# Recommendation forward pass: pair products in two halves with a layer 1 step between them, shared gather moved to the even block's first group

## The chip, the core and the metric

The kernel runs on one core of one Trainium2 chip. The metric is the device time of one execution in microseconds (us); lower is better. TensorE is called PE, VectorE DVE, ScalarE ACT, GpSimd POOL.

## The reference

A DLRM forward pass in float32 for a batch of 512 samples: a bottom network on the 13 dense features, one row out of each of 26 embedding tables, all pairwise dot products of the 27 vectors, and a top network.

```
x = relu(x @ bot_w0.T + b0); x = relu(x @ bot_w1.T + b1); x = relu(x @ bot_w2.T + b2)   # 13 -> 512 -> 256 -> 128
ly = emb_W[t][idx[t]]                            # 26 tables x 12500 rows x 128
T = concat([x, ly])                              # (512, 27, 128)
Z = einsum('bid,bjd->bij', T, T)[:, LI, LJ]      # 351 pairs
z = relu(concat([x, Z]) @ top_w0.T + b)          # 479 -> 1024
z = relu(z @ top_w1.T + b)                       # 1024 -> 1024
p = sigmoid(z @ top_w2.T + b)                    # 1024 -> 1
```

## The kernel before, in words

After the bottom network the batch is worked through in 16 blocks (`BLOCKS`) of 32 samples, numbered 0 to 15 below. A pair of blocks, one even and one odd, needs 13 gathers: six columns of 128 rows for each block (four tables by 32 samples each), and one column that both share (the last two tables, 64 samples). POOL issues the 104 gathers one after another (L221); they depend on nothing that PE does, since every gathered row has its own place in `rows`. What PE does for block m, in the order that is written out by hand in the `tensor` function:

- first group of transposes (L388, `embeddings(m, 0)`): four gathered columns into PSUM bank `em0`, copied to `vecs` by ACT (L236);
- second group (`embeddings(m, 1)`): the block's other two columns into bank `em1`, copied by DVE (L335). In block 0 and in the odd blocks from 1 to 13 it also holds the shared column of a pair (for the odd ones, of the next pair), which DVE copies at L347, and DVE copies the `x` column at L348;
- the pair products (L466): 32 small matmuls, which the trace shows as 64, from `vecs` into bank `zb`; ACT copies them as one piece of 208 columns to `zs` (L262). In block 15 alone the products go in two halves, `zb` copied by ACT and `spare` by DVE (L352);
- rearrangement of the pairs into `rr` (L483), which waits for `zs`; DVE transposes `rr` to `r` (L358);
- top layer 0: the `x` part (L417) and then twelve matmuls with `r` (L495; the trace shows 24), which wait for `r`. ACT takes the result to `h0` (L268), DVE transposes it to `h0_t` (L365);
- top layer 1 of the block before (L406): eight steps of four matmuls (eight in the trace), dealt out between the parts above, so that PE has work while ACT and DVE answer. The tuple `HELD = (2, 4, 6, 7, 8)` says up to which step it has come before the second transposes, before the products, before the rearrangement, before the layer 0 matmuls, and before the next block's first transposes. `HELD_LAST` does the same for blocks 14 and 15, and `MIDDLE` says where the last gathered column's own transpose (L393) falls in block 15.

Each engine runs its own instructions in order, and semaphores carry the waits across. In block 14 the tuple is `(3, 5, 7, 7, 8)`: no layer 1 step stands between rearrangement and layer 0.

Of the kernel before, what the change touches and what calls it, by code (L numbers as in the profile page):

```python
# [42 lines left out]
HELD = (2, 4, 6, 7, 8)  # L43
HELD_LAST = ((3, 5, 7, 7, 8), (2, 4, 6, 7, 8))
MIDDLE = 3


def program(nc, idx, bot_first, bot_biases, bot_rest, top_w0x_t, top_w0z_t, top_w1_t, top_rest, emb, out):
    with ExitStack() as ctx:
# [102 lines left out]
        def shared_pairs(m):  # L152
            return [0] if m == 0 else [(m + 1) // 2] if m % 2 == 1 and m < BLOCKS - 1 else []
# [4 lines left out]
        def cols_of(m, h):  # L158
            pair, b = divmod(m, 2)
            first = pair * GP + b * FULL  # L160
            own = list(range(first, first + H0G) if h == 0 else range(first + H0G, first + FULL))
            return own + [p * GP + 2 * FULL for p in shared_pairs(m) if h == 1]
# [12 lines left out]
        def shared_src():  # L175
            a = (FULL - H0G) * P
            return em[1][:, a:a + P].rearrange("p (t v) -> p v t", t=REST)
# [48 lines left out]
        def _(act):  # L226
# [27 lines left out]
            for m in range(BLOCKS):  # L254
                groups = GB if m < BLOCKS - 1 else ZH
                if m < BLOCKS - 1:
                    act.wait_ge(z_mm, m + 1)
                else:
                    act.wait_ge(zh_mm, 1)
# [12 lines left out]
                if m < BLOCKS - 1:  # L272
                    embeddings(m + 1)
# [7 lines left out]
        def _(dve):  # L281
# [45 lines left out]

            for m in range(BLOCKS):
                dve.wait_ge(em_mm, 2 * m + 2)
                if m == 0:  # L330
                    dve.wait_ge(cleared, 1)
# [10 lines left out]
                for p in shared_pairs(m):  # L342
                    if p == 0:
                        dve.wait_ge(bot_act, 4)
                    if p > 1:
                        dve.wait_ge(z_mm, 2 * p - 2)
                    nc.vector.tensor_copy(shared_dst(2 * p), shared_src())  # L347
                    nc.vector.tensor_copy(vecs[:, samples(2 * p, 2), 0], x_t[:, 2 * p * Q:(2 * p + 2) * Q]).then_inc(pair_dve, 1)  # L348
                if m == BLOCKS - 1:
                    dve.wait_ge(z_mm, m + 1)  # L350
                    dve.wait_ge(ra_mm, m)
                    nc.vector.tensor_copy(zs[:, 1:NF, ZH:GB].rearrange("p f g -> p g f"),  # L352
                                          spare[:, ZH * TABLES:GB * TABLES].rearrange("p (g f) -> p g f", f=TABLES))\
                        .then_inc(zh_dve, 1)
# [24 lines left out]
        def _(pe):  # L379
            def embeddings(m, h):  # L380
                cols = [c for c in cols_of(m, h) if c != LAST]
                pe.wait_ge(row_in[2 * m + h], 16 * len(cols))
                if m > 0:
                    pe.wait_ge((em_act, em_dve)[h], m)
                    if h == 1 and shared_pairs(m - 1):
                        pe.wait_ge(pair_dve, m // 2 + 1)
                for j, c in enumerate(cols):
                    last = nc.tensor.transpose(em[h][:, j * P:(j + 1) * P], rows[:, c, :], ident[:, :])  # L388
                last.then_inc(em_mm, 1)
# [5 lines left out]
            def layer1(m, first, end):  # L395
# [12 lines left out]
                if end == HC:  # L408
                    last.then_inc(l1_mm, 1)

# [36 lines left out]
            for m in range(BLOCKS):  # L447
# [14 lines left out]
                for g in range(GB):  # L462
                    for s in range(S):
                        v = vecs[:, m % BUFS * Q + s * GB + g, :]
                        to = spare if m == BLOCKS - 1 and g >= ZH else zb
                        last = nc.tensor.matmul(to[s * Q:(s + 1) * Q, g * TABLES:(g + 1) * TABLES], v, v[:, 1:NF],  # L466
                                                start=True, stop=True)
                    if m == BLOCKS - 1 and g == ZH - 1:
                        last.then_inc(zh_mm, 1)
                last.then_inc(z_mm, 1)  # L470

                layer1(m - 1, held[1], held[2])

                pe.wait_ge(z_act, m + 1)
                if m == BLOCKS - 1:
                    pe.wait_ge(zh_dve, 1)
# [11 lines left out]
                layer1(m - 1, held[2], held[3])  # L488
# [9 lines left out]
                layer1(m - 1, held[3], held[4])  # L498
# [79 lines left out]
```

## Time and profile before

| what | us |
| --- | --- |
| median of 3 runs | 151.44 |
| lowest and highest run | 151.3 and 154.05 |
| the profiled execution's own time | 151.53 |
| span of its trace | 149.7 |
| PE busy | 139.4 (93%) |
| POOL busy | 100.7 (67%) |
| DVE busy | 39.3 (26%) |
| ACT busy | 29.5 (20%) |

The profile is one execution. Its span runs from the first to the last record, and 1.83 us of the execution's time lie around it. The ends of matmuls are modelled, so distances between the starts of matmuls are the surer measure, and they are used below. TensorE's granted clock is full in all of the span.

### The profile page before, as it was taken

How to read it: one execution, taken by the hardware profiler on the slowest of the kernel's cores; microseconds unless marked ns; L12 is line 12 of the kernel's file. 1: busy time of each engine (PE TensorE's matmuls, PEld its weight loads, DVE VectorE, ACT ScalarE, POOL GpSimd, SP SyncE). 2: the span in 40 equal slices, each digit the busy share in tenths (PEclk: the TensorE clock that was granted, in tenths of full speed). 3: DMA queues.
4: the chain of work that ended last, by engine and by line, in shares of the span. 5: the costliest groups of instructions: out<-in, count | busy, mean ns of one | idle time of the engine just before them, and what ended most of it. 6: DMA issues, size and time to landing. Idle time of an engine off the chain costs nothing.

```text
span 149.7 us, 6750 instructions
## 1 busy us (share of the span) xinstructions
PE 139.4 (93%) x3100; PEld 79.5 (53%) x3100; DVE 39.3 (26%) x137; ACT 29.5 (20%) x57; POOL 100.7 (67%) x118
## 2 busy tenths in 40 slices
PE   5799958999999999997999999999999879999993
PEld 1234434656565656564555556564646445654682
DVE  3520222231323132310504050403231220404140
ACT  2211132121212121210212121212121202121010
POOL 6777777777777777777777777777777777750000
PEclk9999999999999999999999999999999999999999
DMA  3999996222222222222221222222222222220000
GB/s 72 399 394 393 398 403 219 58 58 54 55 59 55 55 59 56 54 56 56 55 57 55 58 55 57 56 58 54 57 50 56 58 53 57 59 54 3 7 4 1
DMA packets 4932, 14.65 MB, mean 98 GB/s; under 512 B 2164, under 2 KB 2164, under 8 KB 4264
## 3 DMA queue, kind: packets, MB, share of 16 engines
q0 software_dynamic: 3328, 6.82, 17.9%
q1 hardware_dynamic: 1236, 6.68, 11.5%
q10 hardware_dynamic: 340, 0.73, 1.3%
q8 instruction: 24, 0.39, 1.1%
q14 instruction: 4, 0.03, 0.1%
HBM read 14.22 MB, written 0.00 MB: 95 GB/s over the span
## 4 chain that ended last, share of the span: by engine, by line
POOL 58%; issue 19%; PE 17%; DMA 4%; DVE 1%; ACT 0%; DVEq 0%; ACTq 0%
POOL rows L221 58%; PE l L406 7%; PE l L495 3%; DMA rows<-in_emb,idx_all 2%; PE em L388 2%; DMA idx_raw<-in_idx 1%; PE l L516 1%; PE em L516 1%; PE zb L466 1%; PE l L417 1%; PE rr L483 0%; ACT h L268 0%; DVE junk L375 0%; PE spare L466 0%; DVE idx_cut L286 0%
## 5 line engine op out<-in xcount | busy, mean ns | idle before, releaser
L221 POOL DMA_INDIRECT rows<-in_emb,idx_all x104 | 98.4, 946 | 31.9 <-issue 31.4
L406 PE MATMUL l<-w,h_t 128*32 128x256 f32 x960 | 68.1, 383 | 0.4 <-DVE h_t L365 0.4
L406 PEld LDWEIGHTS l<-w,h_t 128*32 128x32 f32 x960 | 28.2, 109 | 18.0 <-DVE h_t L365 3.4
L495 PE MATMUL l<-w0z,r 128*32 128x256 f32 x384 | 24.7, 380 | 0.7 <-issue 0.6
L388 PE MATMUL em<-ident,rows 128*128 128x128 f32 x103 | 18.1, 289 | 1.1 <-DMA rows<-in_emb,idx_all 1.0
L388 PEld LDWEIGHTS em<-ident,rows 128*128 128x128 f32 x103 | 10.9, 140 | 14.7 <-issue 11.3
L495 PEld LDWEIGHTS l<-w0z,r 128*32 128x32 f32 x384 | 12.5, 110 | 10.3 <-issue 1.6
L262 ACT ACTIVATE zs<-zb 128x208 f32<-128x208 f32 (+1 forms) x16 | 8.7, 543 | 43.0 <-PE zb L466 37.4
L365 DVE STREAM_TRANSPOSE h_t<-h 128x256 f32<-128x256 f32 x15 | 6.7, 445 | 36.1 <-PE l L406 31.7
L466 PEld LDWEIGHTS zb<-vecs 128*32 128x32 f32 x992 | 13.2, 110 | 5.0 <-issue 2.0
L466 PE MATMUL zb<-vecs 128*32 128x26 f32 x992 | 13.8, 193 | 1.3 <-DVE vecs L348 1.1
L358 DVE STREAM_TRANSPOSE r<-rr 128x128 f32<-128x128 f32 x16 | 5.1, 317 | 36.2 <-PE rr L483 36.2
L268 ACT ACTIVATE h<-l 128x256 f32<-128x256 f32 x15 | 5.8, 383 | 43.8 <-PE l L495 43.8
L236 ACT ACTIVATE vecs<-em 128x512 f32<-128x512 f32 x16 | 10.1, 634 | 13.2 <-PE em L388 13.2
L417 PE MATMUL l<-w0x,x_t 128*32 128x256 f32 x128 | 10.8, 386 | 1.0 <-issue 0.9
L335 DVE COPY vecs<-em 128x256 f32<-128x256 f32 x15 | 6.4, 426 | 15.2 <-PE em L388 15.2
L483 PEld LDWEIGHTS rr<-ident,zs 128*24 128x24 f32 x320 | 5.8, 102 | 5.3 <-ACT zs L262 5.2
L436 PE MATMUL l<-bx,bot_c 128*128 128x512 f32 x16 | 8.2, 673 | 0.0
L483 PE MATMUL rr<-ident,zs 128*24 128x4 f32 (+7 forms) x320 | 7.0, 209 | 0.8 <-ACT zs L262 0.6
L325 DVE SCALAR_TENSOR_TENSOR junk<-h,rest 128x256 f32<-128x256 f32 x15 | 6.4, 426 | 0.5
L436 PEld LDWEIGHTS l<-bx,bot_c 128*128 128x128 f32 x16 | 3.5, 224 | 5.3 <-issue 4.1
L323 DVE TENSOR_TENSOR h<-l,rest 128x256 f32<-128x256 f32 x15 | 5.8, 385 | 0.0
(73 smaller groups left out, 52.8 us busy)
## 6 DMA issues: line engine op xcount, KB each, us to landing
w<-in_top_w_t SPq DMA_DIRECT2D x4, 1024.0 KB, 14.8
rows<-in_emb,idx_all POOLq DMA_INDIRECT x104, 3.0
w0z<-in_top_w0z_t SPq DMA_DIRECT2D x1, 1536.0 KB, 9.7
bot_c<-in_bot_rest ACTq DMA_DIRECT2D x1, 640.0 KB, 6.2
w0x<-in_top_w0x_t SPq DMA_DIRECT2D x1, 512.0 KB, 4.2
rest<-in_top_rest SPq DMA_DIRECT2D x1, 256.5 KB
bot_a<-in_bot_first ACTq DMA_DIRECT2D x2, 32.5 KB
bot_a<-in_bot_first SPq DMA_DIRECT2D x2, 32.5 KB
```

Source lines behind the costliest of these rows:

```text
L221: nc.gpsimd.indirect_dma_start(rows[:, c, :], None, emb, bass.IndirectOffsetOnAxis(idx_all[:, c:c + 1], 0))\
L236: nc.scalar.activation(em_dst(m, 0), em_src(0), ACT.Copy).then_inc(em_act, 1)
L262: nc.scalar.activation(zs[:, 1:NF, 0:groups].rearrange("p f g -> p g f"), zb[:, 0:groups * TABLES].rearrange("p (g f) -> p g f", f=TABLES) ...
L325: nc.vector.scalar_tensor_tensor(junk[:, :], h1[:, :], 0.0, w2_row, ALU.max, ALU.mult, accum_out=dots[:, m:m + 1]).then_inc(dots_done, 1)
L365: nc.vector.transpose(h0_to, h0[:, :]).then_inc(h0_dve, 1)
L388: last = nc.tensor.transpose(em[h][:, j * P:(j + 1) * P], rows[:, c, :], ident[:, :])
L406: last = nc.tensor.matmul(l1[m % 2][n * Q:(n + 1) * Q, 0:NJ], h0_t[m % 2][:, at, :], w1[:, at, n * NJ:(n + 1) * NJ], start=(at == 0), stop ...
L417: nc.tensor.matmul(l0[j * Q:(j + 1) * Q, 0:NJ], x_t[:, m * Q:(m + 1) * Q], w0x[:, j * NJ:(j + 1) * NJ], start=True, stop=False)
L436: last = nc.tensor.matmul(b[:, :], bw1[:, c, i * P:(i + 1) * P], bx0[:, c, :], start=(c == 0), stop=(c == C0 - 1))
L466: last = nc.tensor.matmul(to[s * Q:(s + 1) * Q, g * TABLES:(g + 1) * TABLES], v, v[:, 1:NF], start=True, stop=True)
L483: last = nc.tensor.matmul(out_a[:, :, at:at + end - first], zs[:, FC * k:FC * (k + 1), :], ident_s[:, :, first:end], start=True, stop=True)
L495: last = nc.tensor.matmul(l0[j * Q:(j + 1) * Q, 0:NJ], r[:, c, :, :], w0z[:, c, j * NJ:(j + 1) * NJ], start=False, stop=(c == FC - 1))
```

## The change

1. The 32 pair products of every block are issued as two halves of 16. The first goes to bank `zb` and is copied by ACT (104 columns), the second to bank `spare` and is copied by DVE (104 columns). Between them stands a piece of layer 1.
2. `HELD` has one entry more, for the place between the halves, and becomes `(2, 4, 5, 6, 6, 8)`: steps before the second transposes, before the first half, before the second half, before the rearrangement, before the layer 0 matmuls (none between this and the one before), before the next block's first transposes (two). `HELD_LAST` and `MIDDLE` change too.
3. The shared column is gathered as the last of the even block's first group, no longer in the odd block ahead of it (or in block 0's second group). It is transposed behind the first group's four, into columns 128 to 255 of bank `rr`, and DVE copies it, and then `x`, ahead of the second group's columns.

```
-HELD = (2, 4, 6, 7, 8)
-HELD_LAST = ((3, 5, 7, 7, 8), (2, 4, 6, 7, 8))
-MIDDLE = 3
+HELD = (2, 4, 5, 6, 6, 8)
+HELD_LAST = ((2, 4, 5, 6, 6, 8), (3, 5, 5, 6, 7, 8))
+MIDDLE = 4
...
         def shared_pairs(m):
-            return [0] if m == 0 else [(m + 1) // 2] if m % 2 == 1 and m < BLOCKS - 1 else []
+            return [m // 2] if m % 2 == 0 else []
...
-            return own + [p * GP + 2 * FULL for p in shared_pairs(m) if h == 1]
+            return own + [p * GP + 2 * FULL for p in shared_pairs(m) if h == 0]
...
-                nc.scalar.activation(zs[:, 1:NF, 0:groups].rearrange("p f g -> p g f"),
-                                     zb[:, 0:groups * TABLES].rearrange("p (g f) -> p g f", f=TABLES), ACT.Copy).then_inc(z_act, 1)
+                nc.scalar.activation(zs[:, 1:NF, 0:ZH].rearrange("p f g -> p g f"),
+                                     zb[:, 0:ZH * TABLES].rearrange("p (g f) -> p g f", f=TABLES), ACT.Copy).then_inc(z_act, 1)
...
+                if m % 2 == 0:
+                    dve.wait_ge(em_mm, 2 * m + 1)
+                    pair_columns(m // 2)
+                    if m > 0:
+                        pair_x(m // 2).then_inc(pair_dve, 1)
                 dve.wait_ge(em_mm, 2 * m + 2)
...
+                dve.wait_ge(z_mm, m + 1)
+                if m > 0:
                     dve.wait_ge(ra_mm, m)
-                    nc.vector.tensor_copy(zs[:, 1:NF, ZH:GB].rearrange("p f g -> p g f"),
+                nc.vector.tensor_copy(zs[:, 1:NF, ZH:GB].rearrange("p f g -> p g f"),
...
+                products(m, zb, 0, ZH).then_inc(zh_mm, 1)
                 layer1(m - 1, held[1], held[2])
+                if m > 0:
+                    pe.wait_ge(zh_dve, m)
+                products(m, spare, ZH, GB).then_inc(z_mm, 1)
+                layer1(m - 1, held[2], held[3])
 
                 pe.wait_ge(z_act, m + 1)
-                if m == BLOCKS - 1:
-                    pe.wait_ge(zh_dve, 1)
+                pe.wait_ge(zh_dve, m + 1)
```

Two places of PE's order show what moves. The first is one even block in the middle (block 2, with layer 1 of block 1 in `l11`). Before, from its first transposes on:

```order
L388 MATMUL em0<-ident,rows 128x128 x4
L406 MATMUL l11<-w1,h0_t1 32x256 x8
L388 MATMUL em1<-ident,rows 128x128 x2
L406 MATMUL l11<-w1,h0_t1 32x256 x8
L466 MATMUL zb<-vecs 32x26 x32
L406 MATMUL l11<-w1,h0_t1 32x256 x8
L483 MATMUL rr<-ident,zs 24x4x26
...
L417 MATMUL l0<-w0x,x_t 32x256 x4
L406 MATMUL l11<-w1,h0_t1 32x256 x4
L495 MATMUL l0<-w0z,r 32x256 x12
L406 MATMUL l11<-w1,h0_t1 32x256 x4
```

The same block after, its shared column being the fifth transpose:

```order
L399 MATMUL em0<-ident,rows 128x128 x4
L399 MATMUL rr<-ident,rows 128x128
L417 MATMUL l11<-w1,h0_t1 32x256 x8
L399 MATMUL em1<-ident,rows 128x128 x2
L417 MATMUL l11<-w1,h0_t1 32x256 x8
L426 MATMUL zb<-vecs 32x26 x16
L417 MATMUL l11<-w1,h0_t1 32x256 x4
L426 MATMUL spare<-vecs 32x26 x16
L417 MATMUL l11<-w1,h0_t1 32x256 x4
L496 MATMUL rr<-ident,zs 24x4x26
...
L436 MATMUL l0<-w0x,x_t 32x256 x4
L508 MATMUL l0<-w0z,r 32x256 x12
L417 MATMUL l11<-w1,h0_t1 32x256 x8
```

One of the two layer 1 steps that stood behind the products now stands between their halves, and the step that stood between rearrangement and layer 0 now stands behind layer 0. The second place is DVE's order in the same block. Before, from the copy of the second group's columns to the end of the block:

```order
L335 COPY vecs<-em 128x32x8
L358 STREAM_TRANSPOSE r<-rr 128x4x4x8
L365 STREAM_TRANSPOSE h_t<-h 128x256
L323 TENSOR_TENSOR h<-l,rest 128x256
L325 SCALAR_TENSOR_TENSOR junk,dots<-h,rest 128x256
```

After, with the copies of the shared column and of `x` in front:

```order
L328 COPY vecs<-rr 128x64x2
L333 COPY vecs<-x_t 128x64
L345 COPY vecs<-em 128x32x8
L357 COPY zs<-spare 128x4x26
L363 STREAM_TRANSPOSE r<-rr 128x4x4x8
L370 STREAM_TRANSPOSE h_t<-h 128x256
L318 TENSOR_TENSOR h<-l,rest 128x256
L320 SCALAR_TENSOR_TENSOR junk,dots<-h,rest 128x256
```

DVE takes one more copy in every block, between the copy of the columns and the transpose of `rr`.

## Rows read from the trace of the kernel before

**Rows 1.** The page: busy time of each engine, share, instructions
```profile
PE 139.4 (93%) x3100; PEld 79.5 (53%) x3100; DVE 39.3 (26%) x137; ACT 29.5 (20%) x57; POOL 100.7 (67%) x118
```
**Rows 2.** The page: the chain that ended last, shares by engine
```profile
POOL 58%; issue 19%; PE 17%; DMA 4%; DVE 1%; ACT 0%; DVEq 0%; ACTq 0%
```
**Rows 3.** Instructions on `rows`: ns min/median/max, first and last start, then landing time
```profile
L221 POOL DMA_INDIRECT rows<-in_emb,idx_all x104: 940/944/1107, 3.9 to 132.7; - x104
...
DMA to landing us min/median/max: 2.5/3.0/6.8
```
**Rows 4.** Timeline, block 2 (start us, us, engine line op, count [idle before <-releaser])
```profile
33.03 1.07 PE L406 MATMUL l<-w,h_t 128*32 128x256 f32 x16
34.03 0.44 PE L388 MATMUL em<-ident,rows 128*128 128x128 f32 x2
...
35.28 0.93 PE L466 MATMUL zb<-vecs 128*32 128x26 f32 x62
...
36.29 0.55 ACT L262 ACTIVATE zs<-zb 128x208 f32<-128x208 f32 x1 [2.58 <-PE zb L466]
...
36.91 0.43 PE L483 MATMUL rr<-ident,zs 128*24 128x104 f32 x18
...
37.61 0.61 PE L406 MATMUL l<-w,h_t 128*32 128x256 f32 x8
38.05 1.48 PE L495 MATMUL l<-w0z,r 128*32 128x256 f32 x24
...
39.88 0.66 PE L388 MATMUL em<-ident,rows 128*128 128x128 f32 x4
40.52 1.07 PE L406 MATMUL l<-w,h_t 128*32 128x256 f32 x16
```
**Rows 5.** Timeline of PE, waits for gathers in blocks 11 and 13
```profile
104.26 0.55 PE L388 MATMUL em<-ident,rows 128*128 128x128 f32 x3 [0.25 <-DMA rows<-in_emb,idx_all]
...
118.65 0.66 PE L388 MATMUL em<-ident,rows 128*128 128x128 f32 x4
119.25 1.07 PE L406 MATMUL l<-w,h_t 128*32 128x256 f32 x16
121.10 0.55 PE L388 MATMUL em<-ident,rows 128*128 128x128 f32 x3 [0.78 <-DMA rows<-in_emb,idx_all]
...
122.46 1.13 PE L466 MATMUL zb<-vecs 128*32 128x26 f32 x64
...
124.28 0.43 PE L483 MATMUL rr<-ident,zs 128*24 128x104 f32 x18
```
**Rows 6.** Timeline of PE, block 14
```profile
130.59 0.71 PE L466 MATMUL zb<-vecs 128*32 128x26 f32 x62
...
131.99 0.43 PE L483 MATMUL rr<-ident,zs 128*24 128x104 f32 x18
...
132.90 1.50 PE L495 MATMUL l<-w0z,r 128*32 128x256 f32 x24
...
134.91 0.64 PE L417 MATMUL l<-w0x,x_t 128*32 128x256 f32 x8
```
**Rows 7.** Timeline, block 15, whose products already go in halves
```profile
137.90 0.33 PE L393 MATMUL spare<-ident,rows 128*128 128x128 f32 x1
...
138.66 0.42 PE L466 MATMUL zb<-vecs 128*32 128x26 f32 x29
...
138.94 0.45 PE L466 MATMUL spare<-vecs 128*32 128x26 f32 x30
...
139.47 0.35 DVE L352 COPY zs<-spare 128x104 f32<-128x104 f32 x1 [0.92 <-PE spare L466]
...
140.09 0.43 PE L483 MATMUL rr<-ident,zs 128*24 128x104 f32 x18
```
**Rows 8.** Timeline of PE, block 0
```profile
20.37 0.91 PE L466 MATMUL zb<-vecs 128*32 128x26 f32 x64 [1.10 <-DVE vecs L348]
...
21.93 0.42 PE L483 MATMUL rr<-ident,zs 128*24 128x104 f32 x18 [0.65 <-ACT zs L262]
```

More of the change, by code:

```diff
@@ L175, in shared_src @@
         def shared_src():
-            a = (FULL - H0G) * P
-            return em[1][:, a:a + P].rearrange("p (t v) -> p v t", t=REST)
+            return rr[:, P:2 * P].rearrange("p (t v) -> p v t", t=REST)
         def shared_dst(m):
@@ L254, in _ @@
             for m in range(BLOCKS):
[L255 to L259, printed above, removed]
+                act.wait_ge(zh_mm, m + 1)
                 if m > 0:
                     act.wait_ge(ra_mm, m)
-                nc.scalar.activation(zs[:, 1:NF, 0:groups].rearrange("p f g -> p g f"),
-                                     zb[:, 0:groups * TABLES].rearrange("p (g f) -> p g f", f=TABLES), ACT.Copy).then_inc(z_act, 1)
+                nc.scalar.activation(zs[:, 1:NF, 0:ZH].rearrange("p f g -> p g f"),
+                                     zb[:, 0:ZH * TABLES].rearrange("p (g f) -> p g f", f=TABLES), ACT.Copy).then_inc(z_act, 1)
                 act.wait_ge(l0_mm, m + 1)
@@ L326, in dot, with pair_columns, pair_x @@
                                                accum_out=dots[:, m:m + 1]).then_inc(dots_done, 1)
-            for m in range(BLOCKS):
+            def pair_columns(p):
+                if p == 0:
+                    dve.wait_ge(cleared, 1)
+                if p > 1:
+                    dve.wait_ge(z_mm, 2 * p - 2)
+                return nc.vector.tensor_copy(shared_dst(2 * p), shared_src())
+            def pair_x(p):
+                if p == 0:
+                    dve.wait_ge(bot_act, 4)
+                return nc.vector.tensor_copy(vecs[:, samples(2 * p, 2), 0], x_t[:, 2 * p * Q:(2 * p + 2) * Q])
+            for m in range(BLOCKS):
+                if m % 2 == 0:
[3 more added lines that the diff above has]
+                        pair_x(m // 2).then_inc(pair_dve, 1)
                 dve.wait_ge(em_mm, 2 * m + 2)
-                if m == 0:
-                    dve.wait_ge(cleared, 1)
                 if m >= BUFS:
@@ L341, in _ @@
                                           spare[:, 0:P].rearrange("p (t u) -> p u t", u=Q)).then_inc(em_dve, 1)
[L342 to L348, printed above, removed]
-                if m == BLOCKS - 1:
-                    dve.wait_ge(z_mm, m + 1)
+                if m == 0:
+                    pair_x(0).then_inc(pair_dve, 1)
+                dve.wait_ge(z_mm, m + 1)
+                if m > 0:
                     dve.wait_ge(ra_mm, m)
-                    nc.vector.tensor_copy(zs[:, 1:NF, ZH:GB].rearrange("p f g -> p g f"),
-                                          spare[:, ZH * TABLES:GB * TABLES].rearrange("p (g f) -> p g f", f=TABLES))\
-                        .then_inc(zh_dve, 1)
+                nc.vector.tensor_copy(zs[:, 1:NF, ZH:GB].rearrange("p f g -> p g f"),
+                                      spare[:, ZH * TABLES:GB * TABLES].rearrange("p (g f) -> p g f", f=TABLES))\
+                    .then_inc(zh_dve, 1)
                 dve.wait_ge(ra_mm, m + 1)
@@ L384, in embeddings @@
                     pe.wait_ge((em_act, em_dve)[h], m)
-                    if h == 1 and shared_pairs(m - 1):
-                        pe.wait_ge(pair_dve, m // 2 + 1)
                 for j, c in enumerate(cols):
-                    last = nc.tensor.transpose(em[h][:, j * P:(j + 1) * P], rows[:, c, :], ident[:, :])
+                    if j == H0G:
+                        to = rr[:, P:2 * P]
+                        if m == 0:
+                            pe.wait_ge(rr_set, 1)
+                        else:
+                            pe.wait_ge(r_dve, m)
+                    else:
+                        to = em[h][:, j * P:(j + 1) * P]
+                    last = nc.tensor.transpose(to, rows[:, c, :], ident[:, :])
                 last.then_inc(em_mm, 1)
@@ L409, in layer1, with products @@
                     last.then_inc(l1_mm, 1)
+            def products(m, to, first, end):
+                for g in range(first, end):
+                    for s in range(S):
+                        v = vecs[:, m % BUFS * Q + s * GB + g, :]
+                        last = nc.tensor.matmul(to[s * Q:(s + 1) * Q, g * TABLES:(g + 1) * TABLES], v, v[:, 1:NF],
+                                                start=True, stop=True)
+                return last
             def x_part(m):
@@ L461, in _ @@
                     pe.wait_ge(z_act, m)
[L462 to L470, printed above, removed]
+                products(m, zb, 0, ZH).then_inc(zh_mm, 1)
                 layer1(m - 1, held[1], held[2])
+                if m > 0:
+                    pe.wait_ge(zh_dve, m)
+                products(m, spare, ZH, GB).then_inc(z_mm, 1)
+                layer1(m - 1, held[2], held[3])
                 pe.wait_ge(z_act, m + 1)
-                if m == BLOCKS - 1:
-                    pe.wait_ge(zh_dve, 1)
+                pe.wait_ge(zh_dve, m + 1)
                 if m == 0:
@@ L487, in _ @@
                     x_part(m)
-                layer1(m - 1, held[2], held[3])
+                layer1(m - 1, held[3], held[4])
                 if m == 0:
@@ L497, in _ @@
                 last.then_inc(l0_mm, 1)
-                layer1(m - 1, held[3], held[4])
+                layer1(m - 1, held[4], held[5])
                 if m < BLOCKS - 1:
```

## The prediction

> **What bounds the kernel now.** I read the busy shares first. PE is busy for 139.4 us of a span of 149.7 [rows 1], so only about 10 us are not PE's, and the change removes no matmul and adds none: it can only shift waits. The chain of waits seems to contradict this, for it puts 58% on POOL and 17% on PE [rows 2]. The reader should see that such a chain takes one path back from the end, and that a single late wait decides which. POOL issues 104 gathers from 3.9 to 132.7 us at one steady pace, (132.7 - 3.9) / 103 = 1.25 us each, and a gather lands about 3.0 us after its start [rows 3]. A pair of blocks takes 13 gathers, so POOL feeds a block per 6.5 x 1.25 = 8.13 us. I then read PE's timeline block by block. A regular block takes less: block 2 goes from step 0 of layer 1 at 33.03 to the same place of block 3 at 40.52, 7.49 us [rows 4]. PE begins late, behind the bottom network, and catches up by some 0.6 us per block, until from block 9 on it waits for gathers now and then: 0.25 us in block 11, 0.78 us in block 13 [rows 5]. These waits lie in the second transposes of odd blocks, which stand behind the shared column of the next pair. Behind block 13 it is PE-bound again: the last column's gather starts at 132.7 and should have landed at about 135.7, while PE comes to its transpose at 137.90 [rows 3, 7]. So two bounds run close together: PE's order of work decides nearly all of the time, and the gathers set a floor about 2.2 us below it.
>
> **What the change does on PE, block by block.** I cut a block at the starts of its parts; each distance holds PE work or a round trip to ACT or DVE, whichever is longer.
>
> *Products to rearrangement.* In block 2 this takes 36.91 - 35.28 = 1.63 us [rows 4]. Over blocks 2 to 13 (first 1.63, last 124.28 - 122.46 = 1.82 [rows 5], twelve blocks) the mean is 1.64. It is the round trip that ends last: ACT starts 1.01 us behind the first product, takes 0.55, and the rearrangement follows 0.07 later [rows 4], together 1.63, against two layer 1 steps of 0.44 each (from 37.61 to 38.05) [rows 4] behind the products. Block 15 shows the new form's pieces: the first half takes 138.94 - 138.66 = 0.28, DVE starts 139.47 - 138.94 = 0.53 behind the start of the second half and takes 0.35 [rows 7]. With one layer 1 step between the halves: 0.28 + 0.44 + 0.53 + 0.35 + 0.07 = 1.67. ACT's half is earlier and off the path (it has the layer 1 step and the second half on top). So +0.03 us: DVE's copy of half the columns is shorter than ACT's of all, but it starts one layer 1 step later, and the one step left behind it (0.44) covers less than its 0.25 + 0.35 + 0.07 of round trip.
>
> *Rearrangement to layer 0.* Before, 38.05 - 36.91 = 1.14 us with a layer 1 step in it [rows 4]. Block 14 already has none there: 132.90 - 131.99 = 0.91 [rows 6]. So -0.23: taking out a step of 0.44 gives only 0.23 back, since 0.21 of it was cover for DVE's transpose of `rr`, and is now waiting.
>
> *Layer 0 to the next transposes.* Before, 39.88 - 38.05 = 1.83 [rows 4]; the moved step makes it longer by all of its 0.43 to 0.44, since nothing waits here. I take +0.43.
>
> *First transposes to layer 1.* Before, 40.52 - 39.88 = 0.64 [rows 4], where layer 1 waits for `h0` to come back through ACT and DVE. In block 13 it is 119.25 - 118.65 = 0.60 [rows 5]. With two steps as cover it should be 0.60 at most: -0.04. The shared column's transpose only moves from the odd block's second group to the even block's first, so a pair has as many as before.
>
> A regular block so costs 0.03 - 0.23 + 0.43 - 0.04 = +0.19 us, and for the 13 blocks 1 to 13 that is +2.5 us.
>
> *Gather waits.* An odd block's second group needs one gather less, hence is ready 1.25 us earlier, and PE itself comes later. Block 13's wait (from 119.25 to 121.10 is 1.85, against 1.00 undisturbed in block 2 [rows 4, 5]) is worth 0.85, block 11's 0.25: -1.1. Late next would be the same group in block 14, whose gathers are neither earlier nor later than before and were not waited for.
>
> *Block 0.* It has no layer 1. The shared copy leaves the path ahead of its products, but `x` comes from ACT hardly earlier, and the one gain is the eviction in two parallel halves: products to rearrangement took 21.93 - 20.37 = 1.56 [rows 8], and without a step the new form's pieces give 0.28 + 0.53 + 0.35 + 0.07 = 1.23. The halves here stand back to back as before, so some of that may not come: -0.3 with the start.
>
> *Block 14.* Its products to rearrangement took 1.40 [rows 6], now 1.67; one step fewer stands ahead of the products (-0.43); behind layer 0 stand two steps instead of one, +0.43, of which 0.26 fills the present wait of the `x` part: from layer 0 at 132.90 to the `x` part at 134.91 are 2.01 [rows 6], against 1.83 + 0.43 - 0.11 = 2.15 then. Together 0.27 - 0.43 + 0.14 = 0.
>
> *Block 15.* The same copies as before; one step moves from behind the products to ahead of them (+0.44), and the rearrangement then comes 1.23 behind the first product instead of 140.09 - 138.66 = 1.43 [rows 7], so +0.2.
>
> Sum: 2.5 - 1.1 - 0.3 + 0 + 0.2 = +1.3 us. The profiled execution took 151.53 us, its span 149.7 and 1.83 around it, which doesn't change: 152.8. The median shown is 151.44, so the profiled one is as good as the median. Since the two smallest waits for gathers (blocks 9 and 12, about 0.1 each) also go, I say 152.6, 0.8% above the median.
>
> *Costs taken as nothing.* DVE has one copy more per block (0.35 [rows 7]), and it is busy for 26% of the span [rows 1]: what is queued behind it is the transpose of `rr`, which needs `rr` and so that copy anyway. The copies of the shared column and of `x` now stand ahead of the second group's copy, at a time when PE does layer 1 of 0.88 us; if they ran late, the products of every second block would be late with them. POOL has the same 104 gathers; only their order changes.
>
> **The unknown size: how long the products take.** The halves of block 15 take 0.28 each, 0.56 in all [rows 7]. In block 2 ACT starts 1.01 behind the first product, and with the 0.25 that DVE takes to start in block 15 the products there lasted 0.76 [rows 4, 7]. So PE loses about 0.2 us within an unbroken run of 128 loads and matmuls, in most blocks. My sum assumes that halves with layer 1 between them don't lose it. The bounds: 0.56 per block, as in block 15, or 0.76 as in block 2; I take the first, as the nearer row in form.
> The Trainium skill (TensorE: Matmul & The Clock Gate, the table at its top) says that TensorE's queue holds 64 instructions. A run of products is 64 weight loads and 64 matmuls in the trace, so it outruns such a queue, and a half (32 and 32) just fits. By this rule the loss goes, as in my sum; but if the loss belongs to the place in the stream and not to the run's length, the sum is 0.2 x 14 higher. The trace agrees only in block 15, whose halves came straight behind one another without the loss, which speaks against the rule as well as for it.
>
> **Rivals.**
> *A, the loss stays (slower).* Every block's products last 0.76 in sum, half of the loss in each half or all in the second. Then products to rearrangement is 1.87, a block costs +0.39, and the total is 152.6 + 0.2 x 14 = 155.4. For it: the loss is in most blocks before. Against: 0.44 of layer 1 gives PE's front end time to fill up. It decides for "slower" from 0.14 us per block.
> *B, the gathers' floor (faster, a little).* Products to rearrangement falls to the best row of before, 1.40 [rows 6], because DVE's copy starts or ends sooner than in block 15. Then a block costs 0.19 - 0.27 = -0.08, the sum is -2.4, and PE runs into the gathers: the last transpose can't come before about 135.8, 2.1 us sooner than 137.90. So 149.4, and no more than 1.4% below the median whatever PE gains. Against it: the round trip is pieced together from rows.
> *C, nothing moves.* The round trips were mostly covered and the moved steps cancel: 151.5. For it: all terms are 0.2 us and less, and modelled ends could be wrong by as much.
>
> **How the numbers follow.** My forecast 0.5, A 0.2, B 0.13, C 0.17. The forecast's neighbourhood reaches from 151.6 to 153.8. The range takes in C, most of B and most of the way to A: 150.2 to 155.0. A difference of 2% (3 us) is about what a measurement of this kernel can tell from no change: faster by that is all but shut out by the floor, 0.04; slower is most of A and the edge of the forecast, 0.2; within 2% 0.76.
>
> **What the profile after would show.** Right: rearrangement to layer 0 at 0.91 in all blocks instead of 1.14; PE idle ahead of layer 0 waiting for DVE's `r`; no wait for gathers from block 9 on, and a chain of waits that no longer follows POOL up to block 13; a regular block of about 7.7 us. Wrong: products to rearrangement far from 1.67 (A or B), a wait for gathers late in the run (B), or a period of 7.5 as before (C).

## The result and the profile after

The changed kernel takes 156.46 us (median, against 151.84 for the kernel before beside it), 1.0275 times as long, 95% interval 1.0223 to 1.0327: slower. The forecast was 152.6 and the range ended at 155.0. The profiled execution took 156.08 us, with a span of 154.2, 4.5 more than before. Here and below a median is over all runs, slow ones among them, while ratios and intervals are of the fast ones alone, so that the two need not match.

The page of the changed kernel, busy times and the chain that ended last:

```profile
PE 142.0 (92%) x3100; PEld 79.1 (51%) x3100; DVE 46.5 (30%) x152; ACT 26.7 (17%) x57; POOL 101.0 (66%) x118
...
PE 89%; issue 4%; DVE 2%; DMA 2%; ACT 1%; SPq 1%; DVEq 0%; ACTq 0%
```

The chain no longer goes through POOL [rows 2], as the prediction said, and no PE row past the weights names a gather as its releaser. In its list of waits one entry has grown instead, layer 0 (L508) behind DVE's transpose of `rr` (L363), in us in total, times, longest us:

```profile
PEld l L508 <- DVE r L363: 8.1, 14, 0.7
...
PE l L508 <- DVE r L363: 0.8, 4, 0.2
```

The same entry of the kernel before:

```profile
PEld l L495 <- DVE r L358: 1.2, 3, 0.5
```

So PE's order of work and its round trips are now the bound all through, and each block is longer than I had worked out. The timeline of the changed kernel, block 9, a typical one:

```profile
93.10 0.44 PE L426 MATMUL zb<-vecs 128*32 128x26 f32 x30
...
93.80 0.44 PE L426 MATMUL spare<-vecs 128*32 128x26 f32 x30
...
93.83 0.37 ACT L257 ACTIVATE zs<-zb 128x104 f32<-128x104 f32 x1 [2.25 <-PE zb L426]
...
94.56 0.34 DVE L357 COPY zs<-spare 128x104 f32<-128x104 f32 x1 [1.82 <-PE spare L426]
...
95.00 0.42 PE L496 MATMUL rr<-ident,zs 128*24 128x104 f32 x18 [0.29 <-issue]
...
95.72 0.32 DVE L363 STREAM_TRANSPOSE r<-rr 128x128 f32<-128x128 f32 x1 [0.81 <-PE rr L496]
...
96.09 1.50 PE L508 MATMUL l<-w0z,r 128*32 128x256 f32 x24 [0.19 <-DVE r L363]
...
98.38 0.66 PE L399 MATMUL em<-ident,rows 128*128 128x128 f32 x4
```

and block 14, whose products come after POOL's last gather has been issued (it starts at 133.1):

```profile
134.33 0.44 PE L426 MATMUL zb<-vecs 128*32 128x26 f32 x30
...
134.85 0.37 ACT L257 ACTIVATE zs<-zb 128x104 f32<-128x104 f32 x1 [2.03 <-PE zb L426]
135.03 0.44 PE L426 MATMUL spare<-vecs 128*32 128x26 f32 x30
...
135.55 0.35 DVE L357 COPY zs<-spare 128x104 f32<-128x104 f32 x1 [1.57 <-PE spare L426]
...
136.00 0.42 PE L496 MATMUL rr<-ident,zs 128*24 128x104 f32 x18
...
136.53 0.32 DVE L363 STREAM_TRANSPOSE r<-rr 128x128 f32<-128x128 f32 x1 [0.63 <-PE rr L496]
...
136.90 1.34 PE L508 MATMUL l<-w0z,r 128*32 128x256 f32 x20
```

The reader should take the distances between starts. The second half follows the first by 0.70 us in both blocks, and PE's own starts are alike. What differs is when the other engine answers: ACT starts 0.73 behind the first product in block 9 and 0.52 in block 14; DVE starts 0.76 behind the second half in block 9 and 0.52 in block 14; DVE's transpose of `rr` starts 0.72 behind the rearrangement's start in block 9 and 0.53 in block 14. Three round trips, each about 0.2 us late. Block 14 gives just the numbers of the prediction (products to rearrangement 1.67, rearrangement to layer 0 0.90), block 9 gives 1.90 and 1.09. Over blocks 1 to 13 the means are 1.88 and, leaving out block 6, 1.01. Block 6 has a stop of PE that names no releaser, and the kernel before has one at the same place; first the changed kernel's row, then that of before:

```profile
71.29 0.42 PE L436 MATMUL l<-w0x,x_t 128*32 128x256 f32 x3 [0.64 <-issue]
```

```profile
68.73 0.42 PE L417 MATMUL l<-w0x,x_t 128*32 128x256 f32 x3 [0.91 <-issue]
```

What causes these stops is open.

PE's period, the length of one block, is so 8.1 us (from 90.25 to 98.38 for block 9's first transposes and block 10's). That is also POOL's pace of 8.13 us per block, but POOL isn't what holds PE: with all gathers running and none waited for, block 0's products to block 14's take 113.8 us against 113.9 here, and with one layer 1 step moved the period falls to about 7.7 (both runs follow). The pieces of my sum came from blocks 14 and 15 of the kernel before.

### The profile page after: what moved, and what is told of

Read it like the earlier page. It is cut to its first block, busy times and chain, and to the rows that moved or that the text cites. A ratio compares the mean times of both kernels' runs of the same rounds, so it can differ in the third digit from the quotient of the medians.

```text
span 154.2 us, 6785 instructions
## 1 busy us (share of the span) xinstructions
PE 142.0 (92%) x3100; PEld 79.1 (51%) x3100; DVE 46.5 (30%) x152; ACT 26.7 (17%) x57; POOL 101.0 (66%) x118
## 4 chain that ended last, share of the span: by engine, by line
PE 89%; issue 4%; DVE 2%; DMA 2%; ACT 1%; SPq 1%; DVEq 0%; ACTq 0%
PE l L417 37%; PE l L508 16%; PE em L399 9%; PE l L455 5%; PE rr L496 4%; PE l L436 4%; PE zb L426 3%; PE spare L426 3%; DMA bot_a<-in_bot_first 2%; DVE r L363 2%; PE zb L448 1%; PE em L441 1%; PE l L529 1%; PE em L529 1%; PE zb L461 1%
## 5 line engine op out<-in xcount | busy, mean ns | idle before, releaser
L417 PE MATMUL l<-w,h_t 128*32 128x256 f32 x960 | 69.0, 384 | 0.4 <-DVE h_t L370 0.4
L417 PEld LDWEIGHTS l<-w,h_t 128*32 128x32 f32 x960 | 27.0, 109 | 15.4 <-issue 4.7
L508 PE MATMUL l<-w0z,r 128*32 128x256 f32 x384 | 25.1, 383 | 1.6 <-DVE r L363 0.8
L508 PEld LDWEIGHTS l<-w0z,r 128*32 128x32 f32 x384 | 11.6, 109 | 14.5 <-DVE r L363 8.1
L357 DVE COPY zs<-spare 128x104 f32<-128x104 f32 x16 | 5.5, 345 | 26.9 <-PE spare L426 26.9
L257 ACT ACTIVATE zs<-zb 128x104 f32<-128x104 f32 x16 | 5.9, 366 | 35.3 <-PE zb L426 35.3
L496 PE MATMUL rr<-ident,zs 128*24 128x104 f32 (+5 forms) x320 | 7.0, 210 | 3.5 <-issue 2.8
L426 PEld LDWEIGHTS zb<-vecs 128*32 128x32 f32 x512 | 7.7, 111 | 3.9 <-issue 1.5
L426 PEld LDWEIGHTS spare<-vecs 128*32 128x32 f32 x512 | 8.8, 111 | 1.4
L363 DVE STREAM_TRANSPOSE r<-rr 128x128 f32<-128x128 f32 x16 | 5.1, 317 | 11.4 <-PE rr L496 11.4
L426 PE MATMUL zb<-vecs 128*32 128x26 f32 x512 | 7.5, 192 | 1.0 <-DVE vecs L333 1.0
L426 PE MATMUL spare<-vecs 128*32 128x26 f32 x512 | 8.1, 192 | 0.0
```

Source lines behind the costliest of these rows:

```text
L363: nc.vector.transpose(r.rearrange("p c s g -> p s c g"), rr[:, 0:P].rearrange("p (s c g) -> p s c g", s=S, g=GB))\
L417: last = nc.tensor.matmul(l1[m % 2][n * Q:(n + 1) * Q, 0:NJ], h0_t[m % 2][:, at, :], w1[:, at, n * NJ:(n + 1) * NJ], start=(at == 0), stop ...
L496: last = nc.tensor.matmul(out_a[:, :, at:at + end - first], zs[:, FC * k:FC * (k + 1), :], ident_s[:, :, first:end], start=True, stop=True)
L508: last = nc.tensor.matmul(l0[j * Q:(j + 1) * Q, 0:NJ], r[:, c, :, :], w0z[:, c, j * NJ:(j + 1) * NJ], start=False, stop=(c == FC - 1))
```

## The experiments

All are built from the changed kernel unless another is named. The code shown is cut (`...`). Where the output isn't the reference's, the expectation says what is left out. Ratios are to the kernel before, with 95% intervals.

**Without the running gathers.** The theories at this point: G, POOL's gathers running alongside delay PE's signals; Q, PE's own supply of instructions loses the time.

```
-                    for c in cols_of(m, h):
+                    for c in [c for c in cols_of(m, h) if c < GP]:
...
-                pe.wait_ge(row_in[2 * m + h], 16 * len(cols))
+                if m < 2:
+                    pe.wait_ge(row_in[2 * m + h], 16 * len([c for c in cols if c < GP]))
...
-                    last = nc.tensor.transpose(to, rows[:, c, :], ident[:, :])
+                    last = nc.tensor.transpose(to, rows[:, c % GP, :], ident[:, :])
```

> The changed kernel with only the first pair's 13 columns gathered; all later blocks transpose those same columns (91 gathers left out, the output of blocks 2 to 15 is that of other rows). PE, ACT and DVE do the same work. Theory G (the running gathers delay PE's signals to ACT and DVE by about 0.2 us): products to rearrangement falls from a mean of 1.87 to 1.67 us as in blocks 14 and 15, rearrangement to layer 0 from 1.02 to 0.91, a block from 8.12 to about 7.75, the time from 156.5 to about 152. Theory Q (PE's own supply of instructions loses the 0.2 us): nothing moves by more than 0.05 us per block, time 156.

Measured: 150.72 us, 0.991 (0.9843 to 0.9978). In each of the blocks 1 to 13 products to rearrangement is 1.67 or 1.68, rearrangement to layer 0 is 0.89 or 0.90. The timeline of this kernel, block 9:

```profile
89.52 0.44 PE L426 MATMUL zb<-vecs 128*32 128x26 f32 x30
...
90.04 0.37 ACT L257 ACTIVATE zs<-zb 128x104 f32<-128x104 f32 x1 [2.03 <-PE zb L426]
90.22 0.44 PE L426 MATMUL spare<-vecs 128*32 128x26 f32 x30
...
90.74 0.35 DVE L357 COPY zs<-spare 128x104 f32<-128x104 f32 x1 [1.57 <-PE spare L426]
...
91.19 0.42 PE L496 MATMUL rr<-ident,zs 128*24 128x104 f32 x18
...
92.08 1.50 PE L508 MATMUL l<-w0z,r 128*32 128x256 f32 x24
```

The same edit on the kernel before:

> The kernel before with only the first pair's 13 columns gathered (91 gathers left out). Theory G: products to rearrangement falls from 1.64 to 1.40 in every block, no wait for gathers is left, a block takes about 7.27 us instead of 7.5, time about 147.5. Theory Q: still 1.63 in most blocks, only the waits for gathers (1.3 us) go: time 150.5.

Measured: 148.55 us, 0.9694 (0.9621 to 0.9767). Products to rearrangement is 1.40 in all blocks where it can be read, not 1.64. Its timeline, a block in the first half:

```profile
51.85 0.71 PE L466 MATMUL zb<-vecs 128*32 128x26 f32 x62
...
52.63 0.56 ACT L262 ACTIVATE zs<-zb 128x208 f32<-128x208 f32 x1 [2.35 <-PE zb L466]
...
53.25 0.43 PE L483 MATMUL rr<-ident,zs 128*24 128x104 f32 x18
...
54.39 1.48 PE L495 MATMUL l<-w0z,r 128*32 128x256 f32 x24
```

ACT starts 0.78 behind the first of an unbroken run of 128 loads and matmuls, where block 2 had 1.01 [rows 4]. Theory Q is out as it stood: the run has as many instructions as ever and loses nothing by itself. That the gathers hold up PE's supply of instructions isn't ruled out by this. In the kernel before the loss lies in PE's own starts: the products' row is 0.93 us long in block 2 [rows 4] and 0.71 here, and in the middle of block 2's products no PE instruction starts for 0.19 us. The gathers cost the kernel before about 4.6 us in all, waits for them included, and the changed one 1.0275 against 0.991, about 5.5 us, though it doesn't wait for them.

**One step put back ahead of layer 0.**

```
-HELD = (2, 4, 5, 6, 6, 8)
-HELD_LAST = ((2, 4, 5, 6, 6, 8), (3, 5, 5, 6, 7, 8))
+HELD = (2, 4, 5, 6, 7, 8)
+HELD_LAST = ((2, 4, 5, 6, 7, 8), (3, 5, 5, 6, 7, 8))
```

> The changed kernel with one of the two layer 1 steps behind layer 0 put back ahead of it (tuple 2, 4, 5, 6, 7, 8, in block 14 too). If the moved step costs what my sum says (given back 0.23 of 0.43 us), rearrangement to layer 0 goes from 1.02 to 1.14 and layer 0 to the next transposes from 2.30 to 1.84, a block from 8.12 to about 7.78, and the time from 156.5 to about 152. If PE's pace is in truth tied to POOL's 8.13 us per block, the block stays at 8.1 and the time within 1 us of 156.5.

Measured: 152.35 us, 1.0024 (0.9957 to 1.0091). Rearrangement to layer 0 is 1.13 to 1.14 again, layer 0 to the next transposes 1.84 or 1.85, products to rearrangement 1.84 on average. The period is about 7.7. One step's place is worth nearly all of the change's loss. It costs more than my 0.20 us a block: 2.30 - 1.84 = 0.46 is added behind layer 0, and only 1.14 - 1.01 = 0.13 is given back ahead of it, 0.33 in sum, since the late transposes of `rr` are no longer hidden.

**The halves back to back, with two steps behind them.**

```
-HELD = (2, 4, 5, 6, 6, 8)
-HELD_LAST = ((2, 4, 5, 6, 6, 8), (3, 5, 5, 6, 7, 8))
+HELD = (2, 4, 4, 6, 7, 8)
+HELD_LAST = ((2, 4, 4, 6, 7, 8), (3, 5, 5, 6, 7, 8))
```

> The changed kernel with both halves of the products back to back, two layer 1 steps behind them and one ahead of layer 0 (tuple 2, 4, 4, 6, 7, 8, in block 14 too). The two copies side by side (0.25 + 0.35 + 0.07 us, 0.2 more with the delay) then lie wholly under 0.88 us of layer 1: products to rearrangement 1.44, a block 7.3 us, until PE runs into the gathers: 150 to 151 us, faster than both kernels. If the halves have a cost of their own, products to rearrangement stays over 1.6 and the time over 151.5.

Measured: 150.86 us, 0.9941 (0.9897 to 0.9985), faster than both kernels, than the one before by 0.6% only. The timeline, block 3:

```profile
44.09 0.44 PE L426 MATMUL zb<-vecs 128*32 128x26 f32 x30
44.39 0.62 PE L426 MATMUL spare<-vecs 128*32 128x26 f32 x29
...
44.80 0.37 ACT L257 ACTIVATE zs<-zb 128x104 f32<-128x104 f32 x1 [2.27 <-PE zb L426]
...
45.09 0.35 DVE L357 COPY zs<-spare 128x104 f32<-128x104 f32 x1 [1.35 <-PE spare L426]
...
45.71 0.43 PE L496 MATMUL rr<-ident,zs 128*24 128x104 f32 x18
```

DVE is done at 45.44, and the rearrangement starts 0.27 later: the copies are wholly covered now. Still it is 1.62 from products to rearrangement here and 1.56 on average, over the 1.44 expected: the gathers' delay now shows within PE's run of products (the second half's row is 0.62 us long, against 0.44 in block 9 above) instead of behind it. A late answer is hidden by this order, a late matmul isn't.

**The parts alone.** The shared gather's part on the kernel before, with whole products and its own tuples (the transpose into `rr` and the order of the copies, not shown, go with it):

```
         def shared_pairs(m):
-            return [0] if m == 0 else [(m + 1) // 2] if m % 2 == 1 and m < BLOCKS - 1 else []
+            return [m // 2] if m % 2 == 0 else []
...
-            return own + [p * GP + 2 * FULL for p in shared_pairs(m) if h == 1]
+            return own + [p * GP + 2 * FULL for p in shared_pairs(m) if h == 0]
```

> The kernel before with the third part of the change alone (shared gather and transposes first in the even block, through bank rr; products whole, the tuples of before). My sum: only the waits for gathers go, 1.1 to 1.3 us, a regular block stays at 7.5, time about 150.6 (152.2 at most, if the new phases against POOL's 1.25 us beat cost more of the 0.2 us delays than before). Rival: moving the shared column costs PE something of its own, a block over 7.6 us and the time over 153.

Measured: 152.12 us against 151.70, with runs from 150.57 to 154.67: unclear. In its profile there is no wait for a gather and the regular block is 7.5 us, as expected; from block 0's products at 21.87 to the end of the span at 149.5 it needs 127.6 us, where the kernel before needed 149.7 - 20.37 = 129.3. What it gains there the profiled execution loses ahead of block 0, in the bottom network, whose length differs by over 1 us between profiles of kernels that are alike up to there (block 0's products start at 20.46 in the changed kernel and at 21.91 in the one with the halves back to back).

The halves and the new tuples, with the shared gather where it was (the edit above in reverse, on the changed kernel):

> The changed kernel with the shared gather back where it was before the change (the halves, the two copies and the new tuples kept). If the loss is the halves' and the moved steps', products to rearrangement stays near 1.87, rearrangement to layer 0 near 1.02, and the time is 156 to 157. If the shared column had a part in it, the time falls under 155.

Measured: 156.88 us, 1.0278 (1.0217 to 1.034); products to rearrangement 1.87 on average. The whole loss is in the halves and the tuples; the shared column has no part in it.

The halves back to back alone, on the kernel before (steps and shared gather as before; the lines are against the changed kernel, and the shared gather's edit is taken back too):

```
-HELD = (2, 4, 5, 6, 6, 8)
-HELD_LAST = ((2, 4, 5, 6, 6, 8), (3, 5, 5, 6, 7, 8))
-MIDDLE = 4
+HELD = (2, 4, 4, 6, 7, 8)
+HELD_LAST = ((3, 5, 5, 7, 7, 8), (2, 4, 4, 6, 7, 8))
+MIDDLE = 3
```

> The kernel before with halves and two copies side by side in every block, but the steps as before (halves back to back, two steps behind, one ahead of layer 0; blocks 14 and 15 as before) and the shared gather where it was. Products to rearrangement should be 1.44 to 1.6 as in the run without a step between (before 1.64), but PE then waits more for gathers in the odd blocks, since it comes to them sooner: 151 us, 0.5 us under before at most. If halves cost PE something, over 152.5.

Measured: 151.86 us, 0.9972 (0.9923 to 1.0021): the halves as such cost nothing that shows, and bring nothing that shows.

**What about a gather delays the signals.** Three kernels with few gathers and something else in their place. Plain transfers of the same size from SP:

```
+            for i in range(91):
+                if i >= 3:
+                    sp.wait_ge(fill_in[i % 3], 16 * (i // 3))
+                sp.dma_start(fill[i % 3][:, :], emb[i * P:(i + 1) * P, :]).then_inc(fill_in[i % 3], 16)
```

> The changed kernel with few gathers, and 91 plain transfers of the same size (128 rows of 512 bytes) sent by SP in their place, at most three under way, into tiles that nobody reads: transfers without POOL. If the transfers' writes or their completion signals delay PE's signals, products to rearrangement is over 1.8 again in many blocks, time 154 to 156. If only POOL's way of starting them matters, it stays 1.67 and the time near 150.7.

Measured: 152.43 us, and 1.67 in all blocks. The same loop on POOL:

> The changed kernel with few gathers (91 left out), and 91 plain transfers of the same size started by POOL in their place, at most three under way. The same transfers started by SP delayed nothing. If it is enough that POOL starts them in software, products to rearrangement is over 1.8 again in most blocks and the time near 155 or more; if only the indirect gather does it, 1.67 in all blocks and about 151.

Measured: 152.68 us, and 1.67 in all blocks from 1 to 14. SP's transfers had all landed by 98 us and POOL's by 111, so blocks 1 to 9 and 1 to 10 tell; the plain transfers followed one another every 0.8 and 1.0 us on average, closer than the gathers. So neither the bytes nor the completions nor POOL's part in starting a plain transfer delays anything. Short iotas on POOL:

```
+            for i in range(250):
+                if i > 1:
+                    gp.wait_ge(fill_set, i - 1)
+                nc.gpsimd.iota(fill[i % 2][:, :], [[1, 96]], base=0, channel_multiplier=0).then_inc(fill_set, 1)
```

> The changed kernel with few gathers (91 left out), and POOL kept busy by 250 short iotas with a wait between each, no transfer. In the run with long memsets one DVE copy was held for 81 us, so POOL's writes and DVE's copies share something; with gaps between short iotas DVE should get through, with delays of under 0.5 us. If POOL's writes also delay PE's signals, ACT (which reads PSUM) starts later than 0.52 behind the first product; if not, ACT starts at 0.52 in all blocks and only DVE's copies are longer.

Measured: 153.69 us, ACT at 0.51 or 0.52 and 1.67 in all blocks. The iotas ended at about 60 us, so only blocks 1 to 4 tell anything; they are as clean as the rest. The higher times of these three single runs lie ahead of block 0, whose products start at 21.66, 22.29 and 23.89 in them and at 19.95 in the run with few gathers. Long memsets on POOL:

```
+            for i in range(91):
+                if i > 1:
+                    gp.wait_ge(fill_set, i - 1)
+                nc.gpsimd.memset(fill[i % 2][:, :], 0.0).then_inc(fill_set, 1)
```

> The changed kernel with few gathers (91 left out, the rows of the first pair used in all blocks), and POOL given 91 memsets of about 1 us each in their place, which write a tile nobody reads: POOL is busy but starts no transfer. If POOL's own work or its way into the memory delays PE's signals, products to rearrangement is over 1.8 again in most blocks and the time 155 or more. If it is the transfers, it stays 1.67 in all blocks and the time near 150.7.

Measured: 233.8 us. This tells nothing of the signals, since one DVE copy stood still for the memsets' whole length (the last section).

**The gathers put back, with nothing that depends on them.**

```
-                pe.wait_ge(row_in[2 * m + h], 16 * len(cols))
+                if m < 2:
+                    pe.wait_ge(row_in[2 * m + h], 16 * len(cols))
...
-                    last = nc.tensor.transpose(to, rows[:, c, :], ident[:, :])
+                    last = nc.tensor.transpose(to, rows[:, c % GP, :], ident[:, :])
```

> The changed kernel with all 104 gathers issued by POOL as before, but every block transposes the first pair's columns and PE never waits for a later gather (the output of blocks 2 to 15 is that of other rows). It differs from the run with few gathers only in the 91 gathers running alongside. Theory G (a running gather delays PE's signals): products to rearrangement 1.8 to 1.9 again in most blocks, time 156 to 157, as the changed kernel. Rival: the delay needs PE to read the freshly gathered rows or to wait for them; then it stays 1.67 and 151.

Measured: 155.77 us, 1.0234 (1.0173 to 1.0296). The timeline of this kernel, a block in the first half:

```profile
54.00 0.94 POOL L220 DMA_INDIRECT rows<-in_emb,idx_all  x1 [0.30 <-issue]
54.02 0.44 PE L426 MATMUL zb<-vecs 128*32 128x26 f32 x30
...
54.72 0.44 PE L426 MATMUL spare<-vecs 128*32 128x26 f32 x30
54.76 0.37 ACT L257 ACTIVATE zs<-zb 128x104 f32<-128x104 f32 x1 [2.26 <-PE zb L426]
...
55.48 0.34 DVE L357 COPY zs<-spare 128x104 f32<-128x104 f32 x1 [1.82 <-PE spare L426]
```

ACT at 0.74 and DVE at 0.76 again, and layer 0 again about 1.0 behind the rearrangement. The delays need only that gathers run. The 91 gathers are the one difference to the run of 150.72 us.

**Half the gathers at half the pace.**

```
+            for c in range(GP, GP + 45):
+                for _ in range(7):
+                    if k > 1:
+                        gp.wait_ge(fill_set, k - 1)
+                    nc.gpsimd.iota(fill[k % 2][:, :], [[1, 96]], base=0, channel_multiplier=0).then_inc(fill_set, 1)
+                    k += 1
+                nc.gpsimd.indirect_dma_start(rows[:, c, :], None, emb,
+                                             bass.IndirectOffsetOnAxis(idx_all[:, c:c + 1], 0)).then_inc(slow_in, 16)
```

> The same with 45 further gathers instead of 91, and seven short iotas ahead of each, so that a gather starts about every 2.5 us instead of every 1.25. Theory G, with a delay tied to a place in each gather: about half of the round trips are hit, products to rearrangement has a mean near 1.77, and the time lies half way, about 153.5. If each gather only keeps a path busy that matters when it is full, the delays vanish: 151.

Measured: 153.21 us, 1.0098 (1.0058 to 1.0139), half way between 0.991 and 1.0234. Products to rearrangement is 1.67 in all even blocks, and from 1.84 to 2.19 in the odd blocks 3 to 11. Its timeline, blocks 7 and 8:

```profile
75.44 0.44 PE L438 MATMUL zb<-vecs 128*32 128x26 f32 x30
...
76.14 0.44 PE L438 MATMUL spare<-vecs 128*32 128x26 f32 x30
...
76.44 0.95 POOL L233 DMA_INDIRECT rows<-in_emb,idx_all  x1 [0.16 <-issue]
77.16 0.34 DVE L369 COPY zs<-spare 128x104 f32<-128x104 f32 x1 [2.08 <-PE spare L438]
...
77.61 0.42 PE L508 MATMUL rr<-ident,zs 128*24 128x104 f32 x18 [0.36 <-issue]
...
83.35 0.94 POOL L233 DMA_INDIRECT rows<-in_emb,idx_all  x1 [0.16 <-issue]
83.76 0.44 PE L438 MATMUL zb<-vecs 128*32 128x26 f32 x30
...
84.28 0.37 ACT L269 ACTIVATE zs<-zb 128x104 f32<-128x104 f32 x1 [2.04 <-PE zb L438]
84.46 0.44 PE L438 MATMUL spare<-vecs 128*32 128x26 f32 x30
...
84.98 0.35 DVE L369 COPY zs<-spare 128x104 f32<-128x104 f32 x1 [1.57 <-PE spare L438]
```

In block 8 both answers come at 0.52, one of them 0.93 and the other 1.63 us behind a gather's start. In block 7 DVE's was due at about 76.66, 0.22 behind a gather's start, and came at 77.16, 0.5 late. So whether an answer is late hangs on where in a gather it falls. The changed kernel, the run with one step put back and the one with the gathers put back bear this out: a second half that starts 0.57 to 0.61 us behind a gather's start is answered on time (0.52, three cases), and one that starts 0.65 to 0.84 behind is answered at 0.75 to 0.77 (thirteen cases).

**The best order with the tail as before.** The shared gather's new place, halves back to back, and blocks 14 and 15 and `MIDDLE` as in the run with halves alone:

> Halves back to back in every block, shared gather first in the even block, and the steps of blocks 14 and 15 as before the change. Against the run with the changed block 15 (150.86) one step of 0.44 moves from ahead of the last products to behind them, where 0.24 of it is cover: 150.6 us, faster than before by 0.7%. If the gathers' floor already holds, no better than 150.9.

Measured: 151.19 us, 0.9945 (0.9909 to 0.9982). Both kernels with the halves back to back and the shared gather moved are 0.5% to 0.6% faster than before, which is little beside the spread of single runs; the two can't be told apart, so what I expected of the tail (0.2 us) isn't shown.

## Why the prediction was wrong

*What bounds the kernel* held: PE's order of work decides; the chain's path through POOL was one late wait, and it went. The gathers' waits went, and the shared column's part cost nothing.

*Products to rearrangement* failed, and it is the term by which the total went wrong. I had taken +0.03 us per block, 1.67 against 1.64. The 1.67 was put together from pieces of block 15, and without gathers it is exact to 0.01 in every block. But the 1.64 of before was read while gathers ran, and holds about 0.24 us that they cost: without them it is 1.40. I compared a disturbed row with undisturbed pieces. Like with like it is 1.88 against 1.64 under gathers and 1.67 against 1.40 without. The term is +0.24 to +0.27 and not +0.03. The undisturbed size of before was among my rows: block 14's 1.40 [rows 6], which I gave to rival B as the best case of the new form.

*The unknown size* was named, and its cause was wrong. I had seen that the products last 0.76 in block 2 and 0.56 in block 15, laid the difference to the length of the run, and took the row that was nearest in form. The row nearest in circumstance, block 2 with a gather every 1.25 us, was the better one. Rival A, which kept the loss, gave 155.4, the nearest of the four, and its 1.87 from products to rearrangement is what most blocks show; but its mechanism isn't what happens, since in most blocks of the changed kernel the products' starts are on time and the answers are late. That it comes nearest is luck.
The rule of the Trainium skill (TensorE: Matmul & The Clock Gate, the table of specifications at its top) that TensorE's queue holds 64 instructions doesn't account for the loss: without gathers the unbroken run of 128 loads and matmuls takes about 0.53 us in the kernel before (an estimate, ACT's start at 0.78 less the 0.25 that an answer takes in block 15), no more than block 15's two halves.

*Rearrangement to layer 0* was mis-sized: 0.91 forecast, 1.01 measured. Block 14, from which the 0.91 came, answers at 0.53 in both kernels. Before the change a step of layer 1 hid a late transpose of `rr`; with 0.21 us of cover gone, every late answer counts. So the term is -0.13 and not -0.23: the cover was worth more than its part in the undisturbed round trip.

*Layer 0 to the next transposes* was 2.26 in the forecast and is 2.30. Blocks 14 and 15 came out about as said: block 15's products to rearrangement takes 1.26 against 1.23. Block 0's takes 1.36 against 1.23, with gathers running beside it.

The terms together: 0.21 us more for the products and 0.10 for layer 0, over 13 blocks, are 4.0 us; 152.6 + 4.0 = 156.6, and 156.46 was measured. That it fits this well is partly luck. The stops of PE that name no releaser are in no sum, and by what the distances of blocks 6, 10 and 12 have over the usual they come to 2.7 us in the profiled execution before and 1.6 in that after; from profile to profile the terms give 152.8 + 4.0 = 156.8 against 156.08. That the change loses at all was forecast, and its size apart from the gathers was too small: with few gathers the ratios differ by 0.991 - 0.9694, which is 3.3 us, and my sum without the waits for gathers is 2.4; a regular block then costs 0.27 - 0.24 + 0.46 - 0.05 = +0.44 us by the two kernels' rows, where I had +0.19. Over 13 blocks that is 5.7 us, and it is mostly the stops of PE, 3.2 us in the kernel before with few gathers and 0.9 in the changed one, that bring the difference down to about 3.3.

That running indirect gathers cause the delays is shown: they go with the gathers, come back with them though nothing depends on them, and about halve with their number. What is late is not shown: PE's last products, whose ends the trace doesn't record, PE's signal, or the start of the engine that answers; in the kernel before it is PE's own starts. "Signals" is only my name for it. Which part of a gather does it stays open too. Plain transfers from SP and POOL rule out bytes and completions for transfers of that shape; POOL's reading of the indices and what it does for the 128 rows wasn't tried apart from the transfer.

## What to carry to other kernels

Read the pieces of a new round trip from a stretch with the same traffic as the stretch where it will stand; the tail of a kernel, where transfers have ended, is the cleanest and therefore the wrong place. One block won't do either: block 14 of the kernel before was clean (1.40) while gathers still ran, the last of them starting at 132.7 [rows 3, 6]. Where a round trip is just covered, price its cover by its late cases and not by its usual one: here a layer 1 step of 0.44 us gave back 0.13 where it had covered and cost 0.46 where it covered nothing. And two engines that evict halves side by side did not pay here by themselves (0.9972, with 1 in the interval); how much of the cover stands behind the second half counts: products to rearrangement took 1.84 with one of the two steps put between the halves and 1.56 with both behind them.

## What the runs showed of the hardware

An indirect gather of 128 rows, issued by POOL every 1.25 us, makes ACT and DVE start about 0.2 us later in most blocks (0.73 and 0.76 against 0.52 us behind PE's products), up to 0.5 us in single cases, and doesn't lengthen ACT's or DVE's own instructions (0.37 and 0.34 us with gathers, 0.37 and 0.35 without). Plain transfers of the same size and short iotas on POOL don't do this.

The run with long memsets shows something else that I had not expected. The page's clock row, a row for the tile, and DVE's timeline:

```profile
PEclk9999555555555555557999999999999999999999
```

```profile
L228 POOL MEMSET fill<- x91: 965/965/966, 20.0 to 100.4; 128x1024 f32 x91
```

```profile
20.34 81.09 DVE L339 COPY vecs<-x_t 128x64 f32<-128x64 f32 x1
```

One DVE copy from SBUF to SBUF, 0.21 to 0.28 us long otherwise, lasts 81.09 us, from the first memsets to the last, and PE, waiting behind it, falls to the lower level, 1.2 GHz, and is back at 2.4 after the work resumes. The Trainium skill (SBUF — State Buffer, section "SBUF: two separate sides") says that DVE and GpSimd share a port pair under an exclusive lock, and that the loser blocks for the whole of the other's instruction; the trace agrees, and shows more: the copy didn't get in between any two of 91 memsets, of which one started every 0.89 us and each lasted 0.97. In the same loop with short iotas no copy was held (this one lasts 0.26 us at most).
